# A fused four-layer cross-attention block: bias and mask terms taken out of TensorE's loops, folded values copied within SBUF

**Profile.** How to read it: one execution, slowest core, us unless ns; L and a number is a source line. 1 busy time by engine, 2 the same in 40 slices (tenths; PEclk the granted TensorE clock), 3 DMA queues, 4 the chain that set the end, 5 groups by cost and what they waited for, 6 DMA issues and landing times. The chain is left out here.

```text
span 1071.7 us, 16687 instructions
## 1 busy us (share of the span) xinstructions
PE 861.6 (80%) x5208; PEld 661.9 (62%) x5209; DVE 575.7 (54%) x1490; ACT 424.0 (40%) x1332; POOL 390.2 (36%) x517
## 2 busy tenths in 40 slices
PE   5999938799969999977799675999979779733970
PEld 3788825599555777763686452666645658623960
DVE  4798724366454477745343652565631357674534
ACT  4455502133232244432243023788843257511530
POOL 2289973599520000015101501344432302327165
PEclk8999957899975599987899895899989889955995
DMA  9921115243150000020111124000022000003652
GB/s 285 255 87 41 40 56 166 91 124 105 39 111 1 0 1 1 1 79 27 45 54 42 30 82 117 1 1 2 1 73 73 1 27 1 1 13 100 172 149 76
DMA packets 97017, 68.89 MB, mean 64 GB/s; under 512 B 21414, under 2 KB 87818, under 8 KB 96954
## 3 DMA queue, kind: packets, MB, share of 16 engines
q1 hardware_dynamic: 87544, 48.09, 16.3%
q0 software_dynamic: 7008, 18.88, 5.7%
q10 hardware_dynamic: 2402, 1.12, 0.4%
HBM read 48.70 MB, written 19.34 MB: 63 GB/s over the span
## 5 line engine op out<-in xcount | busy, mean ns | idle before, releaser
L1104 ACT ACTIVATE probsT<-psum 128x640 f32<-128x640 f32 x112 | 78.8, 704 | 110.8 <-PE psum L732 110.5
L716 PE MATMUL psum<-keys,qT 128*128 128x308 f32 x320 | 118.4, 481 | 2.4 <-DVE qT L1428 0.9
L1662 DVE TENSOR_TENSOR hid<-hid,psum 128x256 f32<-128x256 f32 (+1 forms) x88 | 42.2, 503 | 87.3 <-ACT hid L1199 87.3
L974 PE MATMUL psum<-xnT,region_r 128*128 128x128 f32 (+1 forms) x672 | 88.3, 286 | 0.3 <-DVE region_r L1669 0.3
L1815 POOL DMA_INDIRECT xn_all<-sorted_out,pos x48 | 46.2, 962 | 112.4 <-DMA sorted_out<-y_out 78.6
L974 PEld LDWEIGHTS psum<-xnT,region_r 128*128 128x128 f32 (+1 forms) x672 | 81.8, 196 | 1.8 <-issue 0.5
L1898 POOL DMA_INDIRECT sorted_in<-xn_all,pos x64 | 62.3, 974 | 42.9 <-DVE pos L1571 24.3
L1098 ACT ACTIVATE probs<-psum,row_max 128x77 f32<-128x77 f32 x256 | 68.9, 342 | 9.6 <-DVE row_max L1399 9.6
L716 PEld LDWEIGHTS psum<-keys,qT 128*128 128x128 f32 x320 | 57.8, 211 | 17.8 <-issue 5.5
L1199 ACT ACTIVATE hid<-psum 128x256 f32<-128x256 f32 (+1 forms) x88 | 37.0, 448 | 79.6 <-PE psum L974 79.6
L756 PE MATMUL psum<-region_a,probsT 128*128 128x72 f32 (+1 forms) x480 | 66.4, 290 | 0.6 <-DVE x L1283 0.6
(11 more groups left out here) (255 smaller groups left out, 2030.6 us busy)
## 6 DMA issues: line engine op xcount, KB each, us to landing
region_b<-in_L_ffn_up_weights POOLq DMA_DIRECT2D x9, 512.0 KB, 4.1
region_c<-in_L_ffn_down_weights POOLq DMA_DIRECT2D x9, 512.0 KB, 4.4
region_a<-in_L_ffn_W SPq DMA_DIRECT2D x2, 2048.0 KB
sorted_in<-y_out SPq DMA_DIRECT2D x2, 2048.0 KB, 13.1
region_c<-sorted_in SPq DMA_DIRECT2D x16, 256.0 KB, 3.1
sorted_out<-region_c SPq DMA_DIRECT2D x16, 256.0 KB, 2.4
xin<-sorted_in SPq DMA_DIRECT2D x48, 64.0 KB, 1.8
sorted_out<-y_out SPq DMA_DIRECT2D x48, 64.0 KB, 1.6
```

Of the source, the lines that this page charges most:

```text
L716: last = mm(o, q[:, :], keys[:, ds(at_k, UW // 2)], start=True, stop=l in (0, 3))
L974: last = mm(bank(2 * w + k, (i * C + c) * P, (i * C + c + 1) * P, parts=cn), up_now[k][:, (2 * i + w) * F + c0:(2 * i + w) * F + c0 + cn], ...
L1104: run(probsT[k][:, :], psum[:, TRANSPOSED:TRANSPOSED + TW], ACT.Copy).then_inc(s["probsT_sbuf"], 1)
L1662: last = tt(hid[k][0:parts, a:b], hid[k][0:parts, a:b], bank(2 + k, a, b, parts=parts), ALU.mult)
```

**Old kernel.**

- median of 3 runs: 1077.64 us (1070.49 to 1083.29)
- the profiled execution: its time: 1073.97 us
- its span: 1071.7 us
- its mean granted TensorE clock: 0.864 of full
- TensorE (PE) busy: 861.6 us (80%), 5208 matmuls
- VectorE (DVE) busy: 575.7 us (54%)
- ScalarE (ACT) busy: 424.0 us (40%)
- GpSimd (POOL) busy: 390.2 us (36%)
- data moved: 68.89 MB, mean 64 GB/s

**Computes.**

```python
for l in range(4):
    x = x + tanh(g_xattn[l]) * attention_l(layernorm(x), context)
    x = x + tanh(g_ffn[l]) * feed_forward_l(layernorm(x))

# L0 attention, 16 heads of 8: biases on q, k, v and on the output
out = softmax(q @ k.T / sqrt(8)) @ v @ Wo + bo        # v holds bv
# L1 attention, 16 heads of 8: relative bias by head, mask by batch and key
scores = where(mask, q @ k.T + rel_bias[:, bucket], -1e9); out = softmax(scores) @ v @ Wo.T
# L2 attention, 16 heads of 64: biases on q, k, v and output, mask by query and key
scores = where(attnMask, -1e4, (Q @ wQ.T + wQ_b) @ k.T / 8); out = softmax(scores) @ v @ wOut.T + wOut_b
# L2 feed-forward (dense butterfly)
h = butterfly(gelu(butterfly(x @ W_exp + b_exp) + up_bias)); y = h @ W_con + b_con + down_bias
# L3 attention: 8 heads of 16 with rotary positions; L0, L1, L3 feed-forward: routed experts
```

**Modification.**

- L1: GpSimd adds the mask (as 0 or a huge negative number) to the relative bias, once per tile, into two buffers; VectorE adds the result to the scores as it added the bias. The one-row mask matmul is gone.
- L2: the normalised rows sum to zero, so the last feature can be dropped if its weights are subtracted from the others; the freed feature holds the constant 1 and its weights the query bias. The three-row matmul, its preparation and its loads are gone.
- Output biases: GpSimd adds tanh(gate) x bias to x in L0 attention and before the dense layer; in L2 attention the bias goes into the folded values of head 0.
- L2 keys phase: values come before keys, evacuations are split between VectorE and ScalarE, and the folded values go from SBUF to SBUF in 24 transfers, the first batch's 12 first. The phase's barrier doesn't wait for them; the attend of tile 0 and that of tile 4 do.

```diff
+        bias1_masked = [region_a[:, 512 + k * 2 * UW:512 + (k + 1) * 2 * UW] for k in range(2)]
+        mask1_add = region_a[:, 512 + 4 * UW:512 + 4 * UW + BK]
+        dense_bias = [region_a[:, 12288 + k * D:12288 + (k + 1) * D] for k in range(2)]
...
-                    sp.wait_ge(s["bias_first"], 16)
...
+                    sp.drain().then_inc(s["phase_done"], 1)
+                    from_keys = vw_keys.rearrange("p (b u h e) -> p b u h e", b=B, u=2, e=D)
+                    to_chunks = vw.rearrange("p (b u c e) -> p b u c e", b=B, u=2, e=D)
+                    for b0, b1 in ((0, 1), (1, B)):
+                        sp.wait_ge(s["vw_taken_v"], 2 * b1)
+                        sp.wait_ge(s["vw_taken_a"], 2 * b1)
+                        for h in range(HG):
+                            for c, r0 in enumerate(CHUNKS):
+                                lo = max(h * SK, c * P)
+                                hi = min((h + 1) * SK, (c + 1) * P)
+                                if lo < hi:
+                                    sp.dma_start(to_chunks[lo - r0:hi - r0, b0:b1, :, c, :], from_keys[lo - h * SK:hi - h * SK, b0:b1, :, h, :])\
+                                        .then_inc(s["vw_rest" if b0 else "vw_first"], 16)
+                    sp.wait_ge(s["phase_done"], ENGINES * (no + 1))
+                    continue
...
+                    w, c = (wvT2, j) if j < 8 else (wkT2, j - 8)
...
-                pe.wait_ge(s["kv_evac_v"], z["kv_evac_v"] + 17)
-                for c in range(8):
-                    last = mm(bank(0, 0, BK, parts=16), hid[1][:, c * 16:(c + 1) * 16], kT2[:, c * BK:(c + 1) * BK], start=c == 0, stop=c == 7)
-                last.then_inc(s["kv_psum"], 1)
...
                 for j in range(B * 4):
...
+                    if j < 8:
+                        pe.wait_ge(s["k2_taken"], j + 1)
+                    else:
+                        pe.wait_ge(s["vw_taken_a" if j % 2 else "vw_taken_v"], (j - 8) // 2 + 1)
...
+                        if h == 0:
+                            mm(o, ones_row[0:1, 0:SK], brow[0:1, D:2 * D], start=True, stop=False)
...
                     last.then_inc(s["kv_psum"], 1)
+                pe.wait_ge(s["wq_ones"], 1)
...
                     for half in range(2):
                         o = bank(2 * k + half, 0, UW // 2)
                         at_k = b * (units * UW) + h * UW + half * (UW // 2)
-                        last = mm(o, q[:, :], keys[:, ds(at_k, UW // 2)], start=True, stop=l in (0, 3))
-                        if l == 1:
-                            last = mm(o, ones_bf[0:1, :], mask1_row[0:1, ds(b * SK, SK)].rearrange("p (a k) -> p a k", a=1)
-                                      .to_broadcast([1, HG // 2, SK]), start=False, stop=True)
-                        if l == 2:
-                            last = mm(o, ones_bf[0:3, :], q_bias[:, ds(at_k, UW // 2)], start=False, stop=True)
+                        last = mm(o, q[:, :], keys[:, at_k:at_k + UW // 2], start=True, stop=True)
...
-                    if l == 2 and h == 0 and first_tile:
-                        pe.wait_ge(s["vw_loaded"], 16 * 3 * B)
-                    if l == 2 and h == 0:
-                        mm(bank(OUT, 0, D), ones_row[0:1, :], brow[0:1, 2 * D:3 * D], start=True, stop=False)
+                    if l == 2 and h == 0 and t in (0, QT):
+                        pe.wait_ge(s["vw_rest" if t else "vw_first"], 16 * 12)
                     for i in range(NC):
                         pT = probsT[k][:, i * P:(i + 1) * P]
                         if l == 2:
                             last = mm(bank(OUT, 0, D), pT, vw[:, ds(b * (2 * NC * D) + (h * NC + i) * D, D)],
-                                      start=False, stop=h == 1 and i == NC - 1)
+                                      start=h == 0 and i == 0, stop=h == 1 and i == NC - 1)
...
-                    if l == 0:
-                        mm(o, ones_row[0:1, :], brow[0:1, D:2 * D], start=True, stop=False)
-                    mm(o, outT[:, :], wo[:, :], start=l != 0, stop=True).then_inc(s["proj_psum"], 1)
+                    mm(o, outT[:, :], wo[:, :], start=True, stop=True).then_inc(s["proj_psum"], 1)
...
                         o = bank(6 + n % 2, i * D, (i + 1) * D)
-                        if kind == "dense":
-                            mm(o, ones_row[0:1, :], brow[0:1, 3 * D:4 * D], start=True, stop=False)
                         for c, (c0, cn) in enumerate(cs):
                             w = down_fold[:, c * D:(c + 1) * D] if kind == "dense" else \
                                 down_w[l][0:cn, (E * C + c) * D:(E * C + c + 1) * D]
                             h = ((n % 2) * C + c) * 512 + i * P
-                            last = mm(o, hidT_all[0:cn, h:h + P], w, start=c == 0 and kind != "dense", stop=c == C - 1)
+                            last = mm(o, hidT_all[0:cn, h:h + P], w, start=c == 0, stop=c == C - 1)
...
+                    for j in range(8):
+                        act.wait_ge(s["kv_psum"], z["kv_psum"] + 8 + j + 1)
+                        run(kT2[:, j * BK:(j + 1) * BK], bank(j, 0, BK), ACT.Identity, bias=colk2[:, 8 + j:9 + j]).then_inc(s["k2_taken"], 1)
+                    for j in range(1, B * 4, 2):
+                        act.wait_ge(s["kv_psum"], z["kv_psum"] + 16 + j + 1)
+                        run(vw_group(j), bank(j % 8, parts=SK).rearrange("p (i e) -> p i e", e=D), ACT.Copy).then_inc(s["vw_taken_a"], 1)
+                    for h in range(1, 16, 2):
+                        act.wait_ge(s["kv_psum"], z["kv_psum"] + 32 + h + 1)
                         run(keys[:, :].rearrange("p (b h k) -> p b h k", b=B, k=SK)[:, :, h, :],
-                            bank(2 + h % 6, 0, BK).rearrange("p (b k) -> p b k", k=SK), ACT.Copy, scale=0.125).then_inc(s["kv_evac_a"], 1)
+                            bank(h % 8, 0, BK).rearrange("p (b k) -> p b k", k=SK), ACT.Copy, scale=0.125).then_inc(s["keys_taken_a"], 1)
...
+            def normalise(t, k, out_tile=None, width=D):
+                return nc.vector.tensor_scalar(xin[k][:, 0:width] if out_tile is None else out_tile, x[:, t * D:t * D + width],
...
+                    for k in range(2):
+                        nc.vector.memset(xin[k][:, D - 1:D], 1.0)
...
+                    for j in range(8):
                         dve.wait_ge(s["kv_psum"], z["kv_psum"] + j + 1)
...
+                        nc.vector.tensor_scalar(vT2[:, j * BK:(j + 1) * BK], bank(j, 0, BK), colk2[:, 16 + j:17 + j], None, ALU.add)\
+                            .then_inc(s["v2_taken"], 1)
+                    wq3 = wq2.rearrange("p (c e) -> p c e", e=D)
+                    link(tt(wq3[:, :, 0:D - 1], wq3[:, :, 0:D - 1], wq3[:, :, D - 1:D].to_broadcast([P, 8, D - 1]), ALU.subtract))
+                    copy(wq3[:, :, D - 1:D], colk2[:, 0:8].rearrange("p (c e) -> p c e", e=1)).then_inc(s["wq_ones"], 1)
+                    for j in range(0, B * 4, 2):
+                        dve.wait_ge(s["kv_psum"], z["kv_psum"] + 16 + j + 1)
+                        copy(vw_group(j), bank(j % 8, parts=SK).rearrange("p (i e) -> p i e", e=D)).then_inc(s["vw_taken_v"], 1)
+                    for h in range(0, 16, 2):
+                        dve.wait_ge(s["kv_psum"], z["kv_psum"] + 32 + h + 1)
+                        nc.vector.tensor_scalar(keys[:, :].rearrange("p (b h k) -> p b h k", b=B, k=SK)[:, :, h, :],
+                                                bank(h % 8, 0, BK).rearrange("p (b k) -> p b k", k=SK), 0.125, None, ALU.mult).then_inc(s["keys_taken_v"], 1)
+                    link(tt(bias_x[:, :], dense_bias[0], dense_bias[1], ALU.add))
+                    nc.vector.tensor_scalar(bias_x[:, :], bias_x[:, :], tanh_g[:, 6:7], None, ALU.mult)
                     return
...
+                    nc.vector.tensor_scalar(mask1_add, mask1_raw[:, :], 0.0, BIG_ROW, ALU.is_equal, ALU.mult)
...
+                    copy(qT[0][:, :], cols[:, 2:3].to_broadcast([P, D])).then_inc(s["bv_ready"], 1)
...
+                if l == 0:
+                    dve.wait_ge(s["rel_psum"], 1)
+                    dve.wait_ge(s["tanh_ready"], 1)
+                    nc.vector.tensor_scalar(bias_x[:, :], bank(1, 0, D), tanh_g[:, 0:1], None, ALU.mult)
...
-                    normalise(t, k).then_inc(s["xn_ready"], 1)
+                    normalise(t, k, width=D - 1 if l == 2 else D).then_inc(s["xn_ready"], 1)
...
+                        if h == 0:
+                            dve.wait_ge(s["bias_masked"], z["bias_masked"] + t + 1)
+                        tt(by_head(place), src, by_head(bias1_masked[t % 2][:, h * UW:(h + 1) * UW]), ALU.add)\
                             .then_inc(s["scores_prep"], 1)
                         dve.wait_ge(s["scores_prep"], z["scores_prep"] + u + 1)
...
+                    if l == 0:
+                        dve.wait_ge(s["x_biased"], z["x_biased"] + t + 1)
                     update_x(t, k, y, l, z)
...
+                    if kind == "dense":
```

(63 more changed lines are left out.)

87 lines of the change are left out of this document (26 added, 61 removed).

**Estimate beforehand.** The prediction took TensorE to bound the kernel around the change, with slack on the other engines. Its terms, 17 + 17 + 6 + 10 + 16 - 2 = 64 us, of which it kept 59, gave 1018 us, range 1000 to 1045.

**Outcome.** Change in run time: -8.4%.

The changed kernel takes 987.24 us (median of 4 runs, 984.21 to 989.45) against 1080.47 us (4 runs, 1070.49 to 1090.59) of the kernel before, run beside it. The ratio is 0.9163, with a 95% interval of 0.9086 to 0.9241: faster by some 90 us. The profiled executions differ by 1071.7 - 987.3 = 84.4 us of span, and the stages are compared in these two.

A forecast was written before the change was run, and what follows sets the result against it.

The forecast's parts named there:

- The price of a short matmul: L1 and L2 attention: each 1- or 3-row matmul taken as 0.27 us, 17 us per loop; L2's output bias 16 times some 0.4 us.
- L2 attention, 23 us forecast: L2 attention: removing the three-row bias matmuls saves 17 us and removing the output bias 6 us.
- L1 attention, 17 us forecast: L1 attention: removing the one-row mask matmul from TensorE's loop saves 17 us.
- My strongest counter-case: L0 and L1: GpSimd's adds hold VectorE, small copies delay the first attend; about 1085 us. Chances: 0.03 within 1%, 0.02 slower.
- 2 us for start-up: GpSimd's new bias adds in L1 and x adds in L0, on an engine idle in L1, cost perhaps 2 us.
- the clock may fall with denser matmuls: TensorE's clock: might drop as matmuls stand denser; with L2 meeting ScalarE, a reason to keep 59 of 64 us.
- L0 attention, 5 us forecast: L0's projection: removing the output-bias matmul pair saves some 5 us, partly hidden.
- Dense layer, 5 us forecast: Dense layer: removing the output-bias matmul pair saves some 5 us, partly hidden.
- L2 keys, 16 us forecast: End of L2's keys phase: TensorE's 16.3 us without work goes as copies move under the first tiles; 16 us taken.
- The discount: Whole kernel: 59 us kept of the 64 us sum, as the clock may fall and L2 meets ScalarE.

**Why the forecast was right in direction and too small.**

**Main cause.** A 1- or 3-row matmul took 0.37 us of TensorE's time, not the 0.23 to 0.27 us I had read, and a two-record bias pair 0.6 us, not 0.4; in L1, in L2 and in the dense layer they stood in loops that TensorE bounded. Taking these matmuls out of the kernel before, and doing nothing else, gave a ratio of 0.940 (some 64 us); the whole change had 0.916, in a session in which the kernel before was 1.8% longer. By stages it gave 81 us of the change's 84. The L2 keys phase (47.2 to 27.4 us) and GpSimd's order in L0 (some 9 us) come on top, and GpSimd's new addition takes some 26 us back in L1.

**The price of a short matmul (17 us in each loop, 6 us for L2's output bias): mis-sized.** This is the step that failed. I took the distance from the start of the short matmul to that of the next. The matmuls around it are longer too. In L2 before, a unit's four scores records and two short ones take 1.79 us, after the change 1.06 us, 0.37 us for each short one. What costs is the few rows: with the same mask matmul given 128 rows (127 of them zeros) in L1 a unit takes 1.31 us instead of 1.81 us, 0.13 us for the matmul instead of 0.38. The page "TensorEngine Tiling (Array Packing)" of the Trainium skill, section "Key Properties", says that changing the tiling mode drains TensorE; the trace agrees in so far as the matmuls on both sides of a few-row one, and not it alone, start later, but no run here shows the mode itself.

**L2 attention, 23 us forecast, 29.4 measured.** Each tile gives TensorE 4 x 0.37 us and some 0.6 us of the bias pair back, 2.1 us, but the tile shrinks by 1.50 us only, from 7.74 to 6.24 us. What stops it is ScalarE: in the loop at the full clock it is busy for 80.00 of 80.00 us, TensorE for 76.8. By the first and last update of x, 20 of the 29.4 us lie in the loop and 9 before the first update, where the clock was half for 24 us before the change and for 3.4 us after it (0.91 and 0.98 for the stage).

**L1 attention, 17 us forecast, 18.5 measured: right by accident.** At the full clock the tile did not move, 7.71 and 7.73 us. The one-row matmuls gave back some 25 us (with them left out and nothing in their place the tile is 6.18 us, 16 x 1.53), and GpSimd's addition, which I had called work on an idle engine, took them: VectorE's subtraction with both operands in SBUF takes 2.45 us instead of 0.80 us when it meets the 2.58 us addition, once a tile. Without that addition L1 attention takes 114.4 us instead of 140.8, with 38.5 us less of GpSimd's work in it and 24 us less of VectorE's. My strongest counter-case named exactly this, GpSimd's additions holding VectorE, and I gave it no term in the sum: the sum has 2 us for start-up. The Trainium skill, page "SBUF — State Buffer", section "Who interferes with whom", says that a VectorE instruction with two SBUF inputs contends with a GpSimd instruction that reads SBUF and that the later one blocks; in the trace the addition runs from 389.06 to 391.64 and the subtraction is listed from 389.84 to 392.29, so by that rule 1.80 us is waiting and 0.65 us is left for the work, near the 0.80 us measured alone, so the trace agrees. VectorE's reduction with one SBUF operand, beside the same addition but begun 0.05 us before it, kept its 0.80 us.

**What L1 did gain is the clock.** I wrote that the clock may fall with denser matmuls; it rose, from 0.82 to 0.93 in L1. Of the 18.5 us, 15.5 lie before the third update of x, where the half clock is, and 3 in the last tiles, for which GpSimd has nothing left to add. With one-row matmuls in L1 the four profiles show 0.82, 0.75, 0.85 and 0.75: the kernel before, that with the L1 part undone (twice) and that with GpSimd's order alone. They have 54.6, 81.9, 41.0 and 81.9 us at 1.2 GHz in one stretch near the loop's start; the two of 81.9 us are of executions at the top of their kernel's range, the other two are not. Without them, or with 128 rows in them, five profiles show 0.93 to 0.96 and no stretch over 10.2 us. The cleanest pair differs in the rows alone, in one session: 0.85 with one row and 0.96 with 128, with TensorE busy without a gap in both loops. The times go the same way, 994 to 1018 us in eight runs and 966 to 973 us in four, though more than half of that is the cheaper matmul. In L2, after the same pause of 16 us, the clock came back 24.2 us after the first transpose with the three-row matmuls and 14.0 us without them. So the long stretch goes with the few-row matmuls; how they bring it, and why it is 41 us in one execution and 82 in another, is open.

**L0 attention, 5 us forecast, 8.9 measured: wrong cause.** Leaving the bias matmuls out moved it by 0.3 us. GpSimd's butterfly halves and its per-tile statistics bounded it (102.5 us busy of 133.4, with one idle stretch of 20.0 us before the first tile's statistics, and with VectorE waiting 16.0 us for it at the stage's end). From 22 to 42 us it was busy for 2.5 us, and for 10.3 us with the new order. Two halves ahead and sixteen over 13 tiles instead of 16 alone gave 12.2 us; in the change some 3 of them were lost again, probably to GpSimd's sixteen additions to x, which no run shows apart. I read the new order in the diff and gave it no term.

**Dense layer, 5 us forecast, 9.9 measured.** A bias pair takes 0.41 us to the next start there and 0.6 us with what it does to its neighbours, where I had taken 0.4 us and part of that as hidden. None was: 9.0 us went with the matmuls alone.

**L2 keys, 16 us forecast, 19.8 measured.** Right in its cause. I had counted the 16.3 us in which TensorE waited for the folded values; 13.5 us is that pause, shown by letting the barrier wait for the copies again (27.4 to 40.9 us). The other 6.3 us, from the removed work and the shared evacuations, were not tried apart.

**The discount.** From a sum of 64 us I kept 59, because L2 would meet ScalarE and the clock might fall. The first did happen, and cost some 0.6 us a tile, 10 us by my estimate (2.1 us freed, 1.5 us gained, 16 tiles); the clock rose instead. In the two profiled executions the change gave 84 us (the medians differ by 90) against the 59: L2 attention 6.4 us more than its term, the dense layer 4.9, L0 3.9, L2 keys 3.8, L1 1.5, the discount 5. That L1 adds so little is luck: a price too low by some 8 us and a better clock on one side, 26 us of GpSimd's addition on the other.

**What to carry to other kernels.**

Price a matmul by the distance between the same two instructions with and without it, not by its own row; if a term must go through TensorE as a few rows, pad it with zeros to 128 rows (0.13 us instead of 0.38 us for the mask of L1, the one case that was tried), before moving it elsewhere. An addition on an idle GpSimd is not free if VectorE has instructions with two SBUF operands at the same time; here it cost 26 us against the 7 us of the padded matmul in the same place (140.8, 121.8 and 114.4 us of L1 attention with GpSimd's addition, the padded matmul, and neither). When a bound loop is made shorter, look for the next engine: L2 stopped at ScalarE after 1.5 of 2.1 us. Read the granted clock of each stage before crediting a gain to instructions.

**What the runs showed of the hardware that I had not expected.**

- A bf16 matmul of 308 columns occupied TensorE for 0.13 us with 128 rows and 0.38 us with one row, between float32 matmuls of 128 rows; its listed duration was 0.30 and 0.31 us.
- One-row matmuls in a loop bound by TensorE went with one stretch of 41 to 82 us at 1.2 GHz in a stage of 153 to 172 us, in all four profiles that had them there; the longest stretch of the five others was 10 us. TensorE was busy for 51.25 of 52.00 us within such a stretch.
- A VectorE subtraction with both operands in SBUF took 2.45 us instead of 0.80 us beside a GpSimd addition of 2.58 us; a VectorE reduction with one operand in SBUF, begun 0.05 us before the same addition, kept its 0.80 us.
